# Stacks of heads built in place by SBUF-to-SBUF loads, in a graph attention and graph convolution kernel

## The chip, the cores and the metric

The kernel runs on all 8 cores of one Trainium2 chip, one of 8 batch elements on each core; no data pass between cores. The time is the device time in microseconds of the slowest core.

## The reference

Per core: `x` is 1024 nodes by 128 features, `adj` 1024 x 1024 int32. Two layers, each with a residual and a layer norm:

```
q, k, v = x @ Wq, x @ Wk, x @ Wv                     # 8 heads of 16
w   = softmax(where(adj > 0, q k^T / 4, -1e9))       # 8 x 1024 x 1024
x1  = layernorm(x + (w v) @ Wo + bo)
h   = x1 @ W^T;  e = leaky_relu(h a1 + (h a2)^T)     # 1024 x 1024
out = layernorm(x1 + softmax(where(adj > 0, e, -9e15)) @ h)
```

## The kernel before, in words

**Layout.** Scores are made transposed: a unit is a PSUM slot of 128 keys by 1024 columns, which hold 2 heads x 512 queries in the first query chunk and 4 heads x 256 in the other two. There are 64 units: 32 for the first query chunk (queries 0 to 511: 8 key tiles x 4 pairs of heads) and 16 for each of the other two. For each unit PE multiplies `kst` by `qst` (L605), ACT takes the exponential into a weights buffer (L820, 11 buffers), and DVE multiplies it by the adjacency (`mask_unit`, L1012); in units marked "m" in `MASKED_BY` PE adds the mask in PSUM instead (L610). PE later multiplies weights by values into `acc` (`context`, L630). The second layer follows chunk by chunk, its attention pieces `atts` on DVE, its matmuls at L685.

**Precision.** q and k are f32 products that are split into three bf16 parts each: part 0 is the rounded product, rest = product - part 0, part 1 is the rounded rest, part 2 = rest - part 1. A score is the sum of six products of parts, which is one matmul with 96 rows of contraction: a stack holds, for each head, six blocks of 16 rows. `KPART` and `QPART` say which part stands in which block. A 97th row holds ones (in `kst`) and minus an estimate of the largest score plus a lift (in `qst`), the "shift", made from sums of squares of part 0.

**How the stacks come about before.** The parts are laid out with the feature (head x 16) on the 128 partitions. SP sends them to DRAM (`send_part`, L433) and loads them back with the blocks on partitions (`load_stack`, L445), four heads and 512 columns at a time, three loads per stack: 48, 32 and 16 rows. The shift goes through DRAM too (L437, L451). For the first chunk and heads 0 to 3 the q stack takes another way: PE selects rows with `pick_q` (`stack_heads`, L536), and ACT and DVE copy them to `qst` with the lift (`lift_heads`, L768 and L989).

**What sets the order.** Every engine runs a list written out by hand. `Plan` orders the units and places the contexts some units behind (`CONTEXT_LAG`). `PE_AT`, `ACT_AT` and `DVE_AT` say which other job an engine does behind which unit; -1 stands for ahead of unit 0. An engine waits for semaphores in the order of its list. Slots (three, in turn) are given out in the order of `uses`; a slot is free when its last reader is done. All DMAs are issued by SP, one after the other (`sp_program`): a wait there holds all later issues.

**Jobs that the prediction names.** "xsum" sums x (L1122); "spread" copies two weights (L1115, L1117); "widest" reduces the square sums (L1094); "third" is the third part (L1003), "rest" the first subtraction (`take_first`, L996); "ceiling" makes a bf16 tile of the adjacency for the second layer (L1054); "mask" on ACT makes the tile that PE's masks need (L807); "bias" adds the bias to x (L1060); "fold" and "vsum" are small products with the second layer's weights and of the values. Raw t is the int32 adjacency of key tile t, 512 KB.

Of the kernel before, what the change touches and what calls it, by code (L numbers as in the profile page):

```python
# [19 lines left out]
ALU = mybir.AluOpType  # L20
# [8 lines left out]
ALPHA = 0.2  # L29
# [10 lines left out]
KPART = (0, 1, 2, 0, 1, 0)  # L40
QPART = (2, 1, 0, 1, 0, 0)
BLOCKS = len(KPART)

K_RUNS = ((0, 0, 3), (3, 0, 2), (5, 0, 1))
Q_RUNS = ((0, 0, 3), (3, 1, 2), (5, 2, 1))
# [5 lines left out]
HEADS = 4  # L51


MASKED_BY = ("sssmsssmsmssmsss" "ssssssssmssssmms" "ssmsssssssssmsss" "ssssmmssssssssmm")
# [6 lines left out]
    1: [("fold", 0)], 3: [("vsum", 0)], 40: [("ctx", 0)], 42: [("ctxT", 0)], 44: [("wo", 0)], 50: [("x1T", 0)],  # L61
    51: [("h", 0)], 52: [("fi", 0)], 55: [("ctx", 1)], 58: [("ctxT", 1)], 60: [("wo", 1)], 64: [("x1T", 1)],
    66: [("h", 1), ("fi", 1)],
}
ACT_AT = {
# [3 lines left out]
}  # L69
DVE_AT = {  # L70
    -1: [("xsum", 0), ("spread", 0), ("widest", 0), ("third_q", 1)], 0: [("usq", 0)], 1: [("third_k", 1)],
    2: [("lengths", 0)], 6: [("ceiling3", 0)], 7: [("ceiling2", 0)], 10: [("ceiling0", 0)], 15: [("ceiling5", 0)],
    17: [("ceiling6", 0)], 21: [("ceiling1", 0)], 27: [("ceiling7", 0)], 28: [("too_far", 0)], 34: [("bias", 0)],
    38: [("div", 0), ("ceiling4", 0)], 42: [("y", 0), ("stats", 0)], 43: [("norm", 0), ("needed", 0)],
# [7 lines left out]
CONTEXT_LAG = [[6, 6], [6, 6], [7, 6]]  # L82
# [17 lines left out]
class Plan:  # L100


    def __init__(self, tiles, heads, unit_cols):
# [3 lines left out]
        for c, (lo, hi) in enumerate(CHUNKS):  # L107
# [6 lines left out]
            if c == 0:  # L114

                turns.sort(key=lambda turn: (turn[0] // 2, turn[1] // HEADS))
# [13 lines left out]
        for u in range(max(after) + 1):  # L130
            if u < UNITS:
# [6 lines left out]
        uses = [("job", use) for use in (("k", 0), ("q", 0), ("heads", 0), ("heads", 1), ("cc", 0))]  # L138
        uses += [(kind, what) for kind, what in self.steps
                 if kind == "unit" or kind == "job" and what[0] not in ("fold", "vsum")]  # L140
# [10 lines left out]
def build_fast(nc, sems, needed, needed_made, out_done, x, xT, adjT, Wq, Wk, Wv, Wo, bo, W, a, out):  # L151
# [14 lines left out]
    BUFFERS = 11  # L166
# [16 lines left out]
    with ExitStack() as ctx:  # L183
# [14 lines left out]
        zeros = sb("zeros", [128, HALF], BF16)  # L198
        headsum = sb("headsum", [128, VW], BF16)
        pick_q_flat = sb("pick_q", [128, HG * 4 * SROWS], BF16)  # L200
        pick_q = pick_q_flat[:].rearrange("p (h i r) -> p h i r", h=HG, i=4)
        lift_row = sb("lift_row", [SROWS, 1], F32)
# [79 lines left out]
        partmem = atts[:, 2:T].rearrange("p t n -> p (t n)")  # L282
        rest = [partmem[:, s * N:(s + 1) * N] for s in range(2)]
        parts = [partmem[:, (2 + 2 * s) * N:(4 + 2 * s) * N].bitcast(BF16)[:, 0:3 * N].rearrange("p (i n) -> p i n", i=3)
                 for s in range(2)]
        squares = [partmem[:, (2 + 2 * s) * N:(4 + 2 * s) * N].bitcast(BF16)[:, 3 * N:4 * N] for s in range(2)]

        scratch = [nc.dram_tensor(f"{n}_scratch", [H, 3, HD, N], BF16, kind="Internal").ap() for n in "qk"]
        shift_scratch = nc.dram_tensor("shift_scratch", [H, N], BF16, kind="Internal").ap()
# [3 lines left out]
        JOBS = ["q", "k", "heads", "cc", "v", "vsum", "ctx", "ctxT", "wo", "x1T", "h", "fi", "out"]  # L293
        full = {j: sem(f"{j}_full") for j in ["unit", *JOBS]}
        taken = {j: sem(f"{j}_taken") for j in JOBS if j not in ("q", "k", "heads", "out")}
# [5 lines left out]
        picks_made = sem("picks_made")  # L301
        heads_made = [sem(f"heads{i}_made") for i in range(HG // 2)]
# [51 lines left out]

        def free_for(use):
# [1549 lines left out]
```

## Time and profile before

| | |
|---|---|
| time, median of 3 runs | 134.38 us (133.66 to 136.7) |
| the profiled execution | 133.92 us |
| its span on the slowest core, number 7 | 132.2 us (all cores: 127.2 to 132.2) |
| busy share of PE, DVE, ACT, POOL | 86%, 80%, 65%, 15% |
| chain that ended last: PE, DVE, ACT, DMA | 40%, 19%, 12%, 7% |
| instructions | 2438 |
| DMA | 10.54 MB, mean 80 GB/s |

Busy shares are of the span of that one core. "Idle before" is the time an engine stood ahead of an instruction, with what ended it. A group of the page is named by line, engine, operation and tile. `atts` in the head is the memory of the later attention pieces, which the parts use first: a subtraction with target `atts` at L996 or L1003 is a rest or a third part.

### The profile page before, as it was taken

Reading aid. Unit: us, or ns where it says so; the run is one execution under the profiler, and the core shown is the slowest. Engines: PE = TensorE matmul, PEld = TensorE weight load, DVE = VectorE, ACT = ScalarE, POOL = GpSimd, SP = SyncE. Lnnn points to the kernel's source line nnn. Section 1 sums busy time; section 2 is a strip of 40 time slices with the busy share of each in tenths; the row PEclk is TensorE's granted clock in tenths of the full one; section 3 lists DMA queues with packets and bytes.
Section 4 is the critical chain, followed back from the end, with each engine's and each line's share of the span. In section 5 each row is a group of like instructions: output and inputs, shape, how many; then the busy total and the mean of one; then the engine's idle time right before and its main releaser. Section 6 shows DMA issues by size and latency. Waiting matters only on the chain.

```text
span 132.2 us, 2438 instructions; the slowest of 8 cores (127.2 to 132.2 us)
## 1 busy us (share of the span) xinstructions
PE 113.7 (86%) x894; PEld 62.5 (47%) x894; DVE 106.0 (80%) x184; ACT 86.5 (65%) x125; POOL 20.5 (15%) x34
## 2 busy tenths in 40 slices
PE   6897975899999999999967998989999799989500
PEld 6642453522222222253725744754664399889500
DVE  4028494899897999997899979999979976797930
ACT  4227558989999999999984699597974311300070
POOL 6908600010000000000000050000040002440230
PEclk9999999999999999999999999999999999999965
DMA  2643567954589439700000000000000000000014
GB/s 37 185 175 95 184 188 179 265 214 92 129 240 397 152 85 160 201 2 0 5 0 0 0 5 0 0 0 5 0 0 7 0 0 0 7 0 0 5 45 129
DMA packets 9343, 10.54 MB, mean 80 GB/s; under 512 B 1177, under 2 KB 8038, under 8 KB 9326
## 3 DMA queue, kind: packets, MB, share of 16 engines
q1 hardware_dynamic: 9326, 10.32, 28.0%
q8 instruction: 9, 0.15, 0.6%
q14 instruction: 8, 0.07, 0.2%
HBM read 8.40 MB, written 1.92 MB: 78 GB/s over the span
## 4 chain that ended last, share of the span: by engine, by line
PE 40%; DVE 19%; ACT 12%; issue 10%; DMA 7%; POOL 5%; SPq 2%; ACTq 1%; POOLq 0%; DVEq 0%
PE acc L630 11%; DVE weights L1012 10%; PE slot L605 9%; ACT weights L820 8%; PE slot L685 5%; DMA qst<-q_scratch 4%; DMA xT_sb<-in_xT 3%; PE slot L519 3%; PE slot L610 3%; PE slot L536 2%; DVE atts L1003 2%; PE slot L670 2%; DVE stats L1042 2%; SPq L445 2%; POOL rstd L944 1%
## 5 line engine op out<-in xcount | busy, mean ns | idle before, releaser
L820 ACT ACTIVATE weights<-slot 128x1024 f32<-128x1024 f32 x64 | 62.3, 1034 | 7.9 <-PE slot L605 4.9
L1012 DVE SCALAR_TENSOR_TENSOR weights<-raw,weights 128x1024 f32<-128x1024 int32 x51 | 59.7, 1217 | 2.5 <-ACT weights L820 2.4
L605 PE MATMUL slot<-qst,kst 97*128 97x256 bf16 (+1 forms) x192 | 38.6, 309 | 3.6 <-DMA kst<-k_scratch 2.4
L630 PE MATMUL acc<-weights,vst 128*17 128x256 f32 (+1 forms) x384 | 34.0, 454 | 0.5 <-DVE weights L1012 0.4
L605 PEld LDWEIGHTS slot<-qst,kst 97*128 97x128 bf16 x192 | 16.8, 98 | 28.3 <-ACT weights L820 12.4
L944 POOL TENSOR_TENSOR rstd<-vareps,minus_half 128x2 f32<-128x2 f32 (+1 forms) x3 | 4.2, 1413 | 77.7 <-DVE vareps L1049 77.7
L685 PE MATMUL slot<-hst,atts 128*128 128x129 f32 x128 | 15.5, 276 | 0.0
L685 PEld LDWEIGHTS slot<-hst,atts 128*128 128x128 f32 x128 | 14.9, 192 | 0.3 <-issue 0.2
L630 PEld LDWEIGHTS acc<-weights,vst 128*17 128x17 f32 x384 | 7.9, 96 | 13.9 <-issue 5.8
L1087 DVE SCALAR_TENSOR_TENSOR atts<-query_exp,key_floor,ceiling 128x256 f32<-128x256 f32 (+2 forms) x20 | 12.0, 654 | 0.0
L610 PE MATMUL slot<-nonedge,minus 128*128 128x256 bf16 (+1 forms) x38 | 10.9, 313 | 0.1
L899 ACT ACTIVATE ctxn<-x,offset,rstd 128x128 f32<-128x128 f32 x6 | 2.4, 480 | 12.1 <-POOL offset L971 12.1
L996 DVE TENSOR_TENSOR atts<-slot,atts 128x512 f32<-128x512 f32 x4 | 2.7, 684 | 6.7 <-ACT atts L775 6.7
L1054 DVE TENSOR_SCALAR ceiling<-raw 128x1024 bf16<-128x1024 int32 x8 | 5.4, 685 | 0.7 <-DMA raw<-in_adjT 0.7
L807 ACT ACTIVATE nonedge<-raw,cutoff 128x1024 bf16<-128x1024 int32 x4 | 4.7, 1165 | 1.4 <-DMA raw<-in_adjT 1.4
L939 POOL TENSOR_TENSOR atts<-atts 128x512 bf16<-128x512 bf16 x4 | 4.9, 1260 | 3.8 <-ACT atts L775 3.8
L775 ACT ACTIVATE atts<-slot 128x512 bf16<-128x512 f32 x4 | 2.3, 591 | 4.8 <-PE slot L519 4.8
L706 PE MATMUL acc<-ones 128*128 128x128 f32 x18 | 4.2, 430 | 1.1 <-POOL ones L913 1.1
L610 PEld LDWEIGHTS slot<-nonedge,minus 128*128 128x128 bf16 x38 | 3.7, 98 | 2.3 <-ACT nonedge L807 0.6
L536 PE MATMUL slot<-atts,pick_q 128*97 128x512 bf16 x16 | 3.8, 382 | 1.0 <-DVE atts L1003 1.0
L854 ACT ACTIVATE xT_sb<-slot 128x256 f32<-128x256 f32 (+1 forms) x3 | 1.4, 455 | 4.7 <-PE slot L663 4.7
L706 PEld LDWEIGHTS acc<-ones 128*128 128x128 f32 x18 | 3.9, 330 | 1.1 <-POOL ones L913 1.1
(126 smaller groups left out, 103.0 us busy)
## 6 DMA issues: line engine op xcount, KB each, us to landing
raw<-in_adjT SPq DMA_DIRECT2D x8, 512.0 KB, 6.6
k_scratch<-atts SPq DMA_DIRECT2D x6, 128.0 KB
kst<-k_scratch SPq DMA_DIRECT2D x4, 192.0 KB, 3.4
qst<-q_scratch SPq DMA_DIRECT2D x3, 192.0 KB, 4.1
xT_sb<-in_xT SPq DMA_DIRECT2D x2, 256.0 KB, 4.4
kst<-k_scratch SPq DMA_DIRECT2D x4, 128.0 KB, 3.5
x_sb<-in_x SPq DMA_DIRECT2D x1, 512.0 KB, 11.0
qst<-q_scratch SPq DMA_DIRECT2D x3, 128.0 KB, 4.2
```

Of the source, the lines that this page charges most:

```text
L536: mm = pe.matmul(ps[0:SROWS, n * HALF:(n + 1) * HALF], pick_q[:, 2 * i + n, at], (squares[0] if at == 3 else parts[0][:, at])[:, 0:HALF], ...
L605: mm = pe.matmul(ps[:, i * w:(i + 1) * w], kst[:, h0 + i, t * 128:(t + 1) * 128], qst[:, h0 + i, cols_of[c]], start=True, stop=not by_pe)
L610: mm = pe.matmul(ps[:, i * w:(i + 1) * w], minus[:], nonedge[:, MASK_TILES.index(t), cols_of[c]], start=False, stop=True)
L630: mm = pe.matmul(acc[VW * i:VW * i + HD + 1, g * HALF:g * HALF + w], vst[:, t, g * HG + i], weights[:, u % BUFFERS, at:at + w], start=(t = ...
L685: mm = pe.matmul(out_place[k], atts[:, j, k * 128:(k + 1) * 128], hst[:, j], start=lead not in banks_begun, stop=(j == T - 1 and k == last))
L706: pe.matmul(acc[:, 0:128], ones[:], ones[:], **kw)
L820: act.activation(weights[:, u % BUFFERS], place(("unit", u))[:], ACT.Exp, scale=SCALE).then_inc(exp_done, 1)
L939: pool.tensor_tensor(squares[s][:, cols], p0, p0, ALU.mult).then_inc(squares_made[s], 1)
L944: pool.tensor_tensor(rstd[:, tt], vareps[:, tt], minus_half[:, tt], ALU.pow).then_inc(rstd_made, 1)
L1012: dve.scalar_tensor_tensor(out=to, in0=raw[:, t, cols_of[c]].unsqueeze(1).to_broadcast([128, per, w]), scalar=0.0, in1=to, op0=ALU.is_gt, ...
L1054: dve.tensor_scalar(ceiling[:, t], raw[:, t], 0, CEILING, ALU.is_gt, ALU.mult).then_inc(ceiling_made[t], 1)
L1087: dve.scalar_tensor_tensor(out=atts[:, j, lo:hi], in0=query_exp[:, lo:hi], scalar=key_floor[:, j:j + 1], in1=ceiling[:, j, lo:hi], op0=ALU ...
```

## The change

The six blocks are now made in place: `parts` holds 6 blocks instead of 3 parts (in the memory of `atts`), ACT writes each part once, and DVE copies it into its other blocks (`copy_part`). One DMA per head then takes 16 partitions x 6 blocks to the 96 rows of the stack, from SBUF to SBUF (`load_pair`, two heads, one semaphore). Heads 0 to 3 are loaded by halves of 512 columns, heads 4 to 7 for all 1024 columns in one DMA each. Both stacks have the rows in the order (dimension, block), and `KPART`, `QPART` pair the same parts in another order. The shift is made by halves and loaded straight from SBUF. Selection matmuls, lifts and scratch tensors are gone. The squares move from POOL to DVE. The square sums go to `acc`; one of four is made ahead of the values, the others behind unit 1. `BUFFERS` goes from 11 to 12. The first 16 units take key tiles 0 to 3 (heads 0 to 3, then 4 to 7) instead of two tiles at a time. PE's warm-up is two matmuls of 512 columns and two of 128 instead of nine of 128, and three more of 512 (`FILLERS`) stand behind the values. The lists of jobs and `MASKED_BY` are new: 12 units instead of 13 are masked by PE.

```
-KPART = (0, 1, 2, 0, 1, 0)
-QPART = (2, 1, 0, 1, 0, 0)
+KPART = (0, 0, 0, 1, 1, 2)
+QPART = (0, 1, 2, 0, 1, 0)
-MASKED_BY = ("sssmsssmsmssmsss" "ssssssssmssssmms" "ssmsssssssssmsss" "ssssmmssssssssmm")
+MASKED_BY = ("sssmsssssmsmssms" "ssssmsmsssssssms" "sssmssssssssssss" "ssssmmssssssssmm")
 PE_AT = {
-    1: [("fold", 0)], 3: [("vsum", 0)], 40: [("ctx", 0)], 42: [("ctxT", 0)], 44: [("wo", 0)],
+    1: [("cc", 0)], 6: [("fold", 0)], 10: [("vsum", 0)], 40: [("ctx", 0)], 42: [("ctxT", 0)], 43: [("wo", 0)],
...
 ACT_AT = {
-    -1: [("mask1", 0), ("v", 0)], 1: [("folded", 0)], 6: [("mask2", 0)], 21: [("mask6", 0)], 27: [("mask7", 0)],
+    1: [("shift", 0), ("mask1", 0)], 6: [("folded", 0)], 7: [("mask2", 0)], 13: [("mask6", 0)], 28: [("mask7", 0)],
...
 DVE_AT = {
-    -1: [("xsum", 0), ("spread", 0), ("widest", 0), ("third_q", 1)], 0: [("usq", 0)], 1: [("third_k", 1)],
-    2: [("lengths", 0)], 6: [("ceiling3", 0)], 7: [("ceiling2", 0)], 10: [("ceiling0", 0)], 15: [("ceiling5", 0)],
-    17: [("ceiling6", 0)], 21: [("ceiling1", 0)], 27: [("ceiling7", 0)], 28: [("too_far", 0)], 34: [("bias", 0)],
...
-    58: [("norm", 1)], 61: [("h", 1)], 62: [("att1", 1), ("att5", 1)], 63: [("att2", 1), ("att4", 1)],
+    1: [("widest", 0)], 2: [("xsum", 0)], 3: [("spread", 0)], 7: [("usq", 0), ("ceiling2", 0)],
+    8: [("lengths", 0)], 11: [("ceiling0", 0), ("ceiling3", 0), ("ceiling6", 0)], 14: [("ceiling5", 0)],
+    21: [("ceiling1", 0)], 22: [("too_far", 0)], 25: [("ceiling7", 0)], 28: [("bias", 0)],
...
+    58: [("norm", 1)], 61: [("h", 1)], 63: [("att2", 1), ("att4", 1), ("att5", 1)], 64: [("att2", 0), ("att3", 1)],
+    66: [("att1", 1)], 67: [("att3", 0)], 68: [("att0", 1)],
...
-                turns.sort(key=lambda turn: (turn[0] // 2, turn[1] // HEADS))
+                turns.sort(key=lambda turn: (turn[0] // FIRST_TILES, turn[1] // HEADS, turn[0] // 2, turn[1]))
...
+            def load_pair(s, i, c):
+                stack = (qst, kst)[s]
+                cols = halves[c] if i < HG // 2 else slice(0, N)
+                sp.wait_ge(blocks_made[s], c + 1 if i < HG // 2 else 2)
+                for h in (2 * i, 2 * i + 1):
+                    sp.dma_start(stack[0:KROWS, h, cols], parts[s][h * HD:(h + 1) * HD, :, cols]).then_inc(stack_in[s, i, c], 16)
...
             load_raw(0)
             load_raw(1)
+            load_pair(1, 0, 0)
+            load_pair(0, 0, 0)
             load_shift(0)
+            load_pair(1, 1, 0)
+            load_pair(0, 1, 0)
+            load_pair(1, 2, 0)
+            load_pair(1, 3, 0)
             load_raw(2)
+            load_pair(0, 2, 0)
             load_raw(3)
+            load_pair(0, 3, 0)
+            load_raw(4)
+            load_pair(1, 0, 1)
+            load_pair(1, 1, 1)
+            load_raw(5)
+            load_raw(6)
             load_shift(1)
+            for i in range(HG // 2):
+                load_pair(0, i, 1)
+            load_raw(7)
+            load_x()
...
             take_first(1, 0)
+            copy_part(1, 0, 0)
             take_first(0, 0)
+            square(0, 0)
             third_part(1, 0)
+            copy_part(0, 0, 0)
             third_part(0, 0)
             take_first(1, 1)
             take_first(0, 1)
-            lift_heads(1)
+            square(0, 1)
+            square(1, 0)
+            square(1, 1)
+            copy_part(1, 1, 0)
+            third_part(1, 1)
+            copy_part(0, 1, 0)
+            third_part(0, 1)
```

In `load_pair` and `copy_part` the first argument is 1 for k and 0 for q. `third_part` ends with the copy of part 1. ACT's list in the head becomes: the four first parts and two second parts, the first shift, the copy of the values, the other two second parts. Its exp of unit 11, which is the first to write the buffer that held k's rest, waits for the last k blocks.

## Rows read from the trace of the kernel before

**Rows 1.** The cores: span and mean granted TensorE clock.

```profile
core 7: 132.2 us, clock 0.979
```

**Rows 2.** The page, busy time by engine.

```profile
PE 113.7 (86%) x894; PEld 62.5 (47%) x894; DVE 106.0 (80%) x184; ACT 86.5 (65%) x125; POOL 20.5 (15%) x34
```

**Rows 3.** The chain of waits: start, duration in us, what.

```profile
17.11 1.11 ACT negshift L787
...
20.91 5.37 DMA qst<-q_scratch
```

**Rows 4.** Exponentials of line 820, on core 7, then core 5.

```profile
L820 ACT ACTIVATE weights<-slot x64: 1017/1024/1120, 22.1 to 98.7; 128x1024 f32<-128x1024 f32 x64
...
L820 ACT ACTIVATE weights<-slot x64: 1016/1026/1126, 18.5 to 94.0; 128x1024 f32<-128x1024 f32 x64
```

**Rows 5.** Timeline of the first unit: start, duration in us, engine, line, operation.

```profile
21.46 1.02 PE L605 MATMUL slot<-qst,kst 97*128 97x512 bf16 x4 [2.44 <-DMA kst<-k_scratch]
...
22.09 1.94 ACT L820 ACTIVATE weights<-slot 128x1024 f32<-128x1024 f32 x2 [0.37 <-PE slot L605]
...
23.21 1.22 DVE L1012 SCALAR_TENSOR_TENSOR weights<-raw,weights 128x1024 f32<-128x1024 int32 x1 [1.79 <-ACT weights L820]
```

**Rows 6.** Timeline at 35 to 46 us.

```profile
35.69 9.75 ACT L820 ACTIVATE weights<-slot 128x1024 f32<-128x1024 f32 x10 [0.26 <-PE slot L610]
...
37.73 3.50 DVE L1012 SCALAR_TENSOR_TENSOR weights<-raw,weights 128x1024 f32<-128x1024 int32 x3
```

**Rows 7.** Waits of DVE, 21 to 105 us: total, times, longest.

```profile
DVE weights L1012 <- ACT weights L820: 2.4, 2, 1.8
DVE x L1064 <- POOL rstd L944: 1.5, 2, 0.9
DVE x_sb L1060 <- DMA bo_all<-in_bo: 1.2, 1, 1.2
DVE ceiling L1054 <- DMA raw<-in_adjT: 0.7, 1, 0.7
```

**Rows 8.** Timeline of the head, then the page's ceiling group.

```profile
8.57 0.69 DVE L996 TENSOR_TENSOR atts<-slot,atts 128x512 f32<-128x512 f32 x1 [5.67 <-ACT atts L775]
...
10.28 0.69 DVE L996 TENSOR_TENSOR atts<-slot,atts 128x512 f32<-128x512 f32 x1 [1.01 <-ACT atts L775]
...
10.87 1.02 PE L519 MATMUL slot<-xT_sb,wq 128*128 128x512 f32 x2
...
10.89 2.55 DVE L1003 TENSOR_TENSOR atts<-atts 128x512 bf16<-128x512 f32 x2
...
16.96 2.05 PE L574 MATMUL acc<-wv,xT_sb 128*128 128x128 f32 x16
...
17.74 1.21 DVE L1122 TENSOR_REDUCE xsum<-xT_sb 128x1 f32<-128x1024 f32 x1
...
18.99 0.22 DVE L1117 COPY wvpad<-wv 128x128 f32<-128x128 f32 x1
...
19.13 1.21 DVE L1094 TENSOR_REDUCE widest<-slot 64x1 f32<-64x1024 f32 x1
...
L1054 DVE TENSOR_SCALAR ceiling<-raw 128x1024 bf16<-128x1024 int32 x8 | 5.4, 685 | 0.7 <-DMA raw<-in_adjT 0.7
```

**Rows 9.** DMA issues at 1, 18.5 to 19.5 us: size, us to landing.

```profile
wk<-in_Wk SPq DMA_DIRECT2D x1, 64.0 KB, 2.2
...
kst<-k_scratch SPq DMA_DIRECT2D x1, 192.0 KB, 3.2
kst<-k_scratch SPq DMA_DIRECT2D x1, 128.0 KB, 3.0
...
kst<-k_scratch SPq DMA_DIRECT2D x1, 64.0 KB, 5.5
```

**Rows 10.** Windows: busy by engine (instructions), clock granted, DMA share, GB/s.

```profile
20.00:25.00 5.00, 3.48 (x20) 1.86 (x20) 2.78 (x7) 4.63 (x11) 0.00 (x0) 1.00 0.91 193
...
40.00:45.00 5.00, 5.00 (x33) 1.05 (x34) 4.29 (x6) 4.97 (x6) 0.00 (x0) 1.00 0.80 316
```

More of the change, by code:

```diff
@@ L136, in __init__ @@
         self.contexts_to = {key: i + 1 for i, key in enumerate(contexts)}
-        uses = [("job", use) for use in (("k", 0), ("q", 0), ("heads", 0), ("heads", 1), ("cc", 0))]
-        uses += [(kind, what) for kind, what in self.steps
-                 if kind == "unit" or kind == "job" and what[0] not in ("fold", "vsum")]
+        uses = [("job", use) for use in (("qk", 0), ("qk", 1), ("v", 0))]
+        uses += [(kind, what) for kind, what in self.steps if kind == "unit" or kind == "job" and what[0] != "cc"]
         uses += [("job", ("tail", i)) for i in range(3)]
@@ L566, in fold_second_layer @@
-                pe.matmul(acc[:, 386:387], dencol[:].rearrange("p h w -> p (h w)"), ones[:, 0:1], **kw).then_inc(setup_mm, 1)
+                ps = place(("job", ("fold", 0)))
+                pe.transpose(ps[:, 0:D], w_of[:], ident[:])
+                pe.matmul(ps[:, D:D + 2], w_of[:], acol[:], **kw)
+                pe.matmul(ps[:, 256:256 + D], w_of[:], awide[:], **kw).then_inc(full["fold"], 1)
             def values():
@@ L704, in pe_program @@
             pe.wait_ge(pool_step, 1)
-            for _ in range(9):
+            clear(0)
+            clear(1)
+            for _ in range(2):
                 pe.matmul(acc[:, 0:128], ones[:], ones[:], **kw)
@@ L710, in pe_program @@
                 project("q", 0, c)
[L711 to L713 removed]
+            square_sums(0, 0)
             values()
+            for _ in range(FILLERS):
+                clear(1)
             for kind, what in plan.steps:
@@ L754, in act_program @@
         def act_program(act):
-            def make_picks():
-                act.wait_ge(pool_step, 6)
-                dims = ident[:, 0:HG * HD].rearrange("p (h d) -> p h d", h=HG)
-                for b in range(BLOCKS):
-                    block = slice(b * HD, (b + 1) * HD)
-                    act.activation(pick_q[:, :, 2 - QPART[b], block], dims, ACT.Copy)
-                act.activation(pick_q[:, :, 3, KROWS], headsum[:, 0:HG], ACT.Copy, scale=-1.0).then_inc(picks_made, 1)
-            def lift_heads(i):
-                act.wait_ge(full["heads"], i + 1)
-                act.wait_ge(dve_consts, 1)
-                act.activation(qst[0:SROWS, 2 * i:2 * i + 2, 0:HALF], place(("job", ("heads", i)))[0:SROWS].rearrange("p (h n) -> p h n", h=2),
-                               ACT.Identity, bias=lift_row[:]).then_inc(heads_made[i], 1)
@@ L782, in second_part, with make_shift @@
-                act.activation(parts[s][:, 1, cols], rest[s][:, cols], ACT.Copy).then_inc(parts_made[s], 1)
-            def make_shift():
-                act.wait_ge(full["cc"], 4)
-                act.activation(negshift[:], place(("job", ("cc", 0)))[0:H], ACT.Identity, bias=lift[:],
+                at = KPART.index(1) if s == 1 else QPART.index(1)
+                act.activation(parts[s][:, at, halves[c]], rest[s][:, halves[c]], ACT.Copy).then_inc(part1_made[s], 1)
+            def make_shift(c):
+                act.wait_ge(full["cc"], c + 1)
+                act.activation(negshift[:, halves[c]], acc[0:H, halves[c]], ACT.Identity, bias=lift[:],
@@ L797, in copy_folded @@
-                act.activation(uwide[:], acc[:, 256:256 + D], ACT.Copy, scale=1.0 - ALPHA).then_inc(setup_copied, 1)
+                act.wait_ge(full["fold"], 1)
+                ps = place(("job", ("fold", 0)))
+                act.activation(wh[:, 0:D], ps[:, 0:D], ACT.Copy)
+                act.activation(wh_tiny[:], ps[:, 0:D], ACT.Copy, scale=TINY)
+                act.activation(wh[:, D:D + 1], ps[:, D + 1:D + 2], ACT.Copy, scale=ALPHA - 1.0)
+                act.activation(wh[:, D + 1:D + 2], ps[:, D + 1:D + 2], ACT.Copy)
@@ L948, in pool_program @@
             link(pool.memset(kst[KROWS:SROWS].rearrange("o h n -> o (h n)").bitcast(F32), TWO_ONES))
-            for c in range(2):
-                square(0, c)
-                square(1, c)
+            pool.memset(uniform[0:1, 0:1], TINY * N)
             pool.wait_ge(unorm_made, 1)
```

269 lines of the change are left out of this document (95 added, 174 removed), and 7 rows, old and new, of tables (ACT_AT, DVE_AT).

## The prediction

> **What bounds the kernel now.** I read the cores first. The time is that of the slowest core, number 7, whose span is 132.2 us [rows 1]. That execution took 133.92 us, so 1.7 us lie around the span, and it is 0.46 us below the median of the runs, 134.38 us. Next the busy shares: PE 86%, DVE 80%, ACT 65% [rows 2]. No engine is full over the whole span, so I split it.
>
> The head is latency. From the projections to the first unit the chain runs over PE, ACT and DVE to the selection matmuls of L536, the square sums, the shift on ACT (1.11 us), its trip through DRAM, and ends with a stack load that lands 5.37 us after its issue [rows 3]. The first exp begins at 22.1 us on core 7 but at 18.5 us on core 5, and both need about 76 us from there to the last one [rows 4]: a slow core is mostly one whose stacks come late.
>
> From the first mask, at 23.2 us [rows 5], VectorE sets the pace, with ACT and PE close behind. A mask comes every 1.16 us (three in 3.50), an exp on ACT every 0.98 us (ten in 9.75) [rows 6]. Between 21 and 105 us DVE idles in a few places only [rows 7]: 1.8 us before its first mask, 0.6 on ACT later, 1.5 on the inverse root, 1.2 on the bias row, 0.7 on an adjacency tile. So what is put into DVE's stream costs its full duration, and an earlier first mask pays in full only if nothing is added behind it.
>
> **The change, part by part.**
>
> *Removed from the head:* the parts' trip to DRAM and back, ACT's picks, the selection matmuls, both lifts, and POOL's four squares. While POOL squared, two third parts took DVE 2.55 us, though a subtraction of that size takes 0.69 alone [rows 8]. I cost the new ones at 0.6 each, back to back.
>
> *Added on DVE:* four squares, four copies of the first part into two more blocks (1,024 bf16 numbers per partition), four of the second part into one. No bf16 copy is in the trace. The bounds for 1,024 numbers are 0.22 us, what a small copy of 128 takes, and 1.21 us, one number per cycle as in the sum of x. The nearest row is the ceiling, 1,024 numbers in 0.68 us with a 4-byte input [rows 8]; with 2 bytes on both sides I take half of it, 0.35 us, 0.2 us for one block, and 0.4 for a square.
>
> *The new head.* PE's warm-up has 1,280 columns instead of 1,152, so the projections begin with the landing of xT as now and end at 11.9 us [rows 8]. DVE: first rest 8.57 to 9.26, copy to 9.6, second rest 10.28 to 10.97, square to 11.35, third K part and copy to 12.2 (K's first half ready), copy to 12.5, third Q part and copy to 13.3 (Q's ready); then two rests to 14.4, three squares to 15.6, K's second half at 16.6, Q's at 17.8. SP issues at 0.45 us each: K pair 0 at 12.2, Q pair 0 at 13.3, the shift at 14.2. From issue to landing the rows have 2.2 us (64 KB with nothing ahead) to 5.5 us [rows 9]; SP's queue is nearly empty then, so I take 2.6: all is there at about 16.8 us (16.4 to 19.7). The shift waits for one square sum only, at 12.1, and ACT has made it by 13.2. PE does the values (1,024 f32 columns, 2.05 us [rows 8]) until 14.2 and then three fillers of 512 such columns, 1.02 us each, until 17.3. So the fillers cover the landing with 0.5 us to spare, and unit 0 starts at 17.3. From PE's start to the first exp it is 0.63 us and from there to the mask 1.12 [rows 5]: first mask at 19.0 us, 4.2 earlier. DVE is free for it from 17.8.
>
> *Moved into DVE's stream.* The widest score (1.21 us and 0.3 for its small steps), the sum of x (1.21) and the two spreads (0.22 each, overlapped) [rows 8] now run where DVE waits for the stacks. In the new order they stand behind units 1, 2 and 3, ahead of masks: +3.0. The last third part of K leaves the stream: -0.65. DVE masks 52 units instead of 51: +1.16. One attention piece goes behind the last normalisation: -0.35. Together +3.1. On ACT the second shift (half of today's 1.11) and the first adjacency mask (1.15) come behind unit 1; they are covered by the 3.0 us of DVE's own jobs in the same stretch. PE has one masked unit less, and its square sums, fold and vsum move by under 1 us and stay covered by ACT. The twelfth buffer costs nothing.
>
> *Waits that go.* The bias is due at unit 28 instead of 34, but its inputs come with less ahead of them; with the waits on ACT and on the tile, 2.5 us of [rows 7] go.
>
> *A wait that comes.* SP now issues the four whole-width K loads (heads 4 to 7, 192 KB each) ahead of raw 2, two Q loads ahead of raw 3, two ahead of raw 4. The new order has tiles 2 and 3 at units 4 and 5: after three masks and the 3.0 us of jobs DVE wants raw 2 at 25.5 us, raw 3 at 26.7. From 40 to 45 us, with raw tiles in flight, the DMA engines moved 316 GB/s at a share of 0.80 [rows 10], so a full queue passes a tile of 512 KB in 1.3 us. With T the time of one whole head in the queue, data flow from 18.3 us and 0.5 to complete, raw 3 lands at 21.4 + 6T. T is at least the issue, 0.45. The nearest rows say that narrow transfers are slow: a 64 KB load on 16 partitions, issued 0.48 us behind one of 128 KB on 32, landed 3.0 us later [rows 9], so the far end for 192 KB is 9 us. That holds completion and strangers; from 20 to 25 us, when the stacks were loaded, the engines were 91% busy at 193 GB/s [rows 10], or 1.0 us for 192 KB. I take 1.2, near the busy rate, since these loads read 16 partitions each: raw 3 at 28.6, a stall of 2.0 us. Q pairs 2 and 3 land about when PE wants them, at units 8 and 10.
>
> **Sum.** -4.2 + 3.1 - 2.5 + 2.0 = -1.6 us, so 133.92 - 1.6 = **132.3 us**. The part behind 105 us has the same work. If PE rather than DVE sets the end of the stream, part of the 1.16 is hidden: bounds -0.5 to +1.
>
> **Rivals.** *Stacks cheap (129 to 131.3, say 130).* With T at 0.8 or less the stall of 2.0 is gone and 130.3 is left. For it: the wide 128 and 192 KB loads land in 3.0 to 3.2 us with others ahead of them [rows 9], the new ones have 2 KB rows, and nothing goes through DRAM. Chance 0.32.
>
> *The stack loads starve the masks (136 to 142, say 139).* Its place is SP's queue from 17 to 36 us: DVE stands ahead of the masks of units 4 and 5 and of ceiling 6, and ACT ahead of mask 6, on tiles queued behind the 16-partition loads. With T = 2.0, twice the busy rate, raw 3 lands at 33.4, and with the half-width loads late by 2.5 in the same way at 36: a stall of 9 instead of 2, 139.3 us. From a stall of 3.6 us, T = 1.5, the kernel is slower than before. For it: the landings of the narrow loads; against it: no stores to DRAM compete, and raw 1 is out of the way early. Chance 0.24.
>
> The Trainium skill, SBUF — State Buffer, section Door 1: The DMA port swizzle, speaks for this rival: bandwidth depends on how many of the 16 ports a transfer's partitions reach, and 16 neighbouring partitions reach four. By its port width and count a head of 192 KB would take an estimated 1.8 us. The late 64 KB landing agrees with it in direction.
>
> *Copies slow (134 to 136, say 135).* At one number per cycle, copies and squares add some 5 us to DVE's head, of which about 3 reach the first mask. Chance 0.08.
>
> The forecast's own case, 131.3 to 133.7, has 0.36.
>
> **How the numbers follow.** Two per cent, about what a measurement of this kernel can tell from no change, lies below 131.7 and above 137.1. Faster: 0.32 of the cheap case and 0.08 of the forecast's lower edge, 0.40. Slower: 0.19 of the starved case. Within: 0.28 + 0.08 + 0.05 = 0.41. The range leaves out a tenth at each end: 129.2 to 138.5.
>
> **What would show it.** First exp at 17.5 to 18.5 us on every core; first mask near 19; copies near 0.35 us; 52 masks; the widest score and the sum of x between the first masks; DVE waiting for raw tiles between 25 and 40 us, 2 us in all. If these waits pass 4 us, or the first mask comes after 21, I am wrong on the slow side; if they are absent and the last mask ends by 99 us, on the fast side.

## The result: slower, and the profile after

The changed kernel takes 141.87 us (median of 4 runs, 141.39 to 142.8). The kernel before, run beside it, took 134.06 us. The ratio is 1.058, with a 95% interval of 1.05 to 1.066: 7.8 us slower. The forecast was 132.3 us in a range that ended at 138.5. In some executions of most of the kernels here the cores of one die or of both show a granted clock near 0.8 and take 8 us or more longer; the times compared below are of executions without that, and where a run had only one such execution it stands without an interval.

All cores have become slower, and the granted clock is lower on all of them. Core spans and clocks of the kernel after, its slowest core and its fastest:

```profile
core 1: 140.2 us, clock 0.915
...
core 6: 135.5 us, clock 0.940
```

The page of core 1, busy time by engine:

```profile
PE 119.5 (85%) x868; PEld 60.6 (43%) x868; DVE 107.3 (77%) x192; ACT 84.2 (60%) x118; POOL 15.8 (11%) x30
```

DVE and ACT have about the work of before [rows 2]; PE is busy 5.8 us longer with 26 matmuls fewer: the same 192 score and 384 context matmuls took 72.6 us before (L605, L630) and 79.1 now (L566, L592), at a lower granted clock. So the 8 us are waiting, and a slower clock behind the waiting. The head is not where they are. Timeline of the kernel after, the first unit:

```profile
16.01 1.02 PE L566 MATMUL slot<-qst,kst 97*128 97x512 bf16 x4 [1.08 <-DMA qst<-negshift]
...
16.64 1.94 ACT L770 ACTIVATE weights<-slot 128x1024 f32<-128x1024 f32 x2 [2.19 <-PE slot L566]
...
17.77 2.36 DVE L959 SCALAR_TENSOR_TENSOR weights<-raw,weights 128x1024 f32<-128x1024 int32 x2 [1.43 <-ACT weights L770]
```

The same three rows stood at 21.46, 22.09 and 23.21 us [rows 5]: the stream starts 5.4 us earlier. Then it loses all of that and more. I counted the exponentials in both timelines (line 820 before on core 7, line 770 after on core 1) and took the start of some of them:

| start of the exp of unit | before, core 7 | after, core 1 | gained (-) or lost in this stretch |
|---|---|---|---|
| 0 | 22.1 | 16.6 | -5.5 |
| 11 | 34.4 | 39.0 | +10.1 |
| 31 | 56.0 | 61.1 | +0.4 |
| 36 | 61.5 | 70.0 | +3.5 |
| 63 | 98.7 | 106.5 | -0.8 |
| end of the span | 132.2 | 140.2 | +0.3 |

Two places hold the whole loss. The first lies between 20 and 39 us. All waits of DVE over 1.5 us between 17 and 115 us (total, times, longest):

```profile
DVE weights L959 <- ACT weights L770: 7.1, 6, 2.7
DVE weights L959 <- DMA raw<-in_adjT: 5.4, 2, 3.0
DVE rden L973 <- PE slot L611: 1.8, 2, 1.4
```

And PE's largest, between 17 and 60 us:

```profile
PE slot L566 <- DMA qst<-atts: 5.4, 3, 2.2
```

Timeline of the kernel after in that stretch. SPq is SyncE issuing DMAs; L424 is `load_pair`, L416 an adjacency tile, L566 the scores, L592 the contexts, L546 and L549 the value sums (`vsum`):

```profile
16.72 3.89 SPq L424 DMA_DIRECT2D kst<-atts  x4
20.65 0.96 SPq L416 DMA_DIRECT2D raw<-in_adjT  x1
21.66 1.61 SPq L424 DMA_DIRECT2D qst<-atts  x2
23.31 1.44 SPq L416 DMA_DIRECT2D raw<-in_adjT  x1
24.79 1.79 SPq L424 DMA_DIRECT2D qst<-atts  x2
...
26.02 1.05 PE L592 MATMUL acc<-weights,vst 128*17 128x512 f32 x8
...
27.29 1.23 DVE L959 SCALAR_TENSOR_TENSOR weights<-raw,weights 128x1024 f32<-128x1024 int32 x1 [3.02 <-DMA raw<-in_adjT]
...
28.96 0.82 PE L566 MATMUL slot<-qst,kst 97*128 97x512 bf16 x3 [1.89 <-DMA qst<-atts]
...
30.91 3.50 DVE L959 SCALAR_TENSOR_TENSOR weights<-raw,weights 128x1024 f32<-128x1024 int32 x3 [2.39 <-DMA raw<-in_adjT]
...
32.59 1.04 PE L566 MATMUL slot<-qst,kst 97*128 97x512 bf16 x2 [2.15 <-DMA qst<-atts]
...
33.55 1.91 PE L592 MATMUL acc<-weights,vst 128*17 128x512 f32 x8
...
34.32 0.15 DVE L1074 TENSOR_TENSOR usq<-ucol 128x2 f32<-128x2 f32 x1
...
35.40 0.59 PE L546 MATMUL slot<-usq,ones 128*128 128x2 f32 x2
...
36.27 0.99 PE L549 MATMUL slot<-xsum,wvpad 128*128 128x1 f32 x4
...
39.03 1.94 ACT L770 ACTIVATE weights<-slot 128x1024 f32<-128x1024 f32 x2 [4.34 <-PE slot L571]
```

Read it from the top. The four K loads of heads 4 to 7 (192 KB each) take SyncE 3.89 us to issue, so raw 2 is issued at 20.65 and raw 3 from 23.31. DVE stands idle for raw 2 until 27.29 and for raw 3 until 30.91. The Q pairs 2 and 3 stand behind those tiles, and PE waits for them until 28.96 and 32.59 (4.0 of its 5.4 us; the other 1.3 are for pair 1). From 33.55 on PE does not wait at all, and is slow: eight context matmuls take 1.91 us, against 1.05 at 26.02. The value sums stand in its stream ahead of unit 11, and unit 11's exp starts at 39.03, after 4.34 us in which ACT had nothing. `usq`, their input from DVE, was made at 34.32 to 34.47, before PE came to them at 35.40, so it held nothing up; on the other seven cores it was ready 0.6 us or more ahead of PE too. The windows of the kernel after (busy by engine with instructions, granted clock, DMA share, GB/s) add what the idling did to PE:

```profile
25.00:30.00 5.00, 3.11 (x20) 1.22 (x21) 1.23 (x1) 3.20 (x10) 0.00 (x0) 1.00 1.02 266
30.00:35.00 5.00, 2.85 (x12) 0.29 (x10) 4.09 (x6) 2.56 (x3) 0.00 (x0) 0.60 1.06 267
35.00:40.00 5.00, 5.00 (x22) 2.60 (x22) 3.88 (x8) 0.97 (x2) 0.56 (x1) 0.50 1.03 295
```

The DMA engines are full in all three. DVE worked 1.23 us of 5 in the first. PE, which had idled 1.9 of 5 us there and 2.2 in the next, was granted 0.60 and then 0.50, its 1.2 GHz level, just when it had a backlog: 22 matmuls fill five microseconds.

The second place is a single idle stretch of ACT. Timeline of the kernel after, core 1; the SPq rows are the flag that decides whether the exact path runs (128 numbers of 4 bytes to DRAM, then back as one row):

```profile
54.24 0.33 SPq L469 DMA_DIRECT2D flag_scratch<-too_far  x1
...
68.50 1.02 ACT L770 ACTIVATE weights<-slot 128x1024 f32<-128x1024 f32 x1 [3.58 <-remote]
...
68.38 0.26 SPq L471 DMA_DIRECT2D too_far_row<-flag_scratch  x1
```

"Remote" means that nothing recorded on this core released it. Seven of the eight cores have such a stretch, 3.2 to 4.4 us long and ending between 66.4 and 68.5 us. Core 6, the fastest, has none with that label, but the same exp (unit 35) waits 1.66 us there, which the profile puts down to PE. The stretch does not end with the flag's DMA: on core 1 the two coincide, but on cores 2, 4 and 7 the second DMA was issued at 59.70, 60.55 and 58.15 us, 7 to 8 us before ACT went on. The kernel before has no such stretch: the longest wait of ACT there on core 7 is 1.92 us, behind a wait of PE for DVE.

### The profile page after: what moved, and what is told of

Read it like the earlier page. It is cut to its first block, busy times and chain, and to the rows that moved or that the text cites. A ratio compares the mean times of both kernels' runs of the same rounds, so it can differ in the third digit from the quotient of the medians.

```text
span 140.2 us, 2376 instructions; the slowest of 8 cores (135.5 to 140.2 us)
## 1 busy us (share of the span) xinstructions
PE 119.5 (85%) x868; PEld 60.6 (43%) x868; DVE 107.3 (77%) x192; ACT 84.2 (60%) x118; POOL 15.8 (11%) x30
## 4 chain that ended last, share of the span: by engine, by line
PE 36%; DVE 15%; ACT 12%; issue 11%; SPq 10%; DMA 5%; POOL 4%; another core or an unknown queue 3%; ACTq 0%; POOLq 0%; DVEq 0%
PE acc L592 10%; ACT weights L770 9%; SPq L424 8%; PE slot L566 7%; DVE weights L959 7%; PE slot L647 5%; DMA qst<-atts 5%; PE acc L508 3%; DVE stats L989 2%; PE slot L632 2%; SPq L416 2%; PE slot L571 2%; PE slot L635 1%; ACT ctxn L848 1%
## 5 line engine op out<-in xcount | busy, mean ns | idle before, releaser
L770 ACT ACTIVATE weights<-slot 128x1024 f32<-128x1024 f32 x64 | 62.2, 1029 | 20.4 <-PE slot L566 9.7
L959 DVE SCALAR_TENSOR_TENSOR weights<-raw,weights 128x1024 f32<-128x1024 int32 x52 | 61.2, 1219 | 12.6 <-ACT weights L770 7.1
L566 PE MATMUL slot<-qst,kst 97*128 97x256 bf16 (+1 forms) x192 | 41.7, 334 | 9.5 <-DMA qst<-atts 5.4
L592 PE MATMUL acc<-weights,vst 128*17 128x256 f32 (+1 forms) x384 | 37.4, 489 | 0.3 <-DVE weights L959 0.2
L566 PEld LDWEIGHTS slot<-qst,kst 97*128 97x128 bf16 x192 | 17.7, 103 | 35.9 <-ACT weights L770 12.4
L647 PE MATMUL slot<-hst,atts 128*128 128x129 f32 x128 | 15.5, 276 | 0.0
L592 PEld LDWEIGHTS acc<-weights,vst 128*17 128x17 f32 x384 | 7.9, 99 | 16.1 <-issue 8.2
L508 PE MATMUL acc<-ones 128*128 128x512 f32 x10 | 6.5, 795 | 1.1 <-POOL ones L862 1.1
L933 DVE TENSOR_TENSOR weights<-slot,atts 128x512 f32<-128x512 f32 x2 | 1.4, 688 | 6.4 <-ACT atts L722 6.4
L780 ACT ACTIVATE ctxT<-acc,vbias 128x256 f32<-128x256 f32 (+1 forms) x6 | 3.2, 544 | 1.9 <-PE acc L592 1.9
L892 POOL TENSOR_TENSOR uroot<-unorm,half 128x1 f32<-128x1 f32 x1 | 0.6, 564 | 31.0 <-DVE denbias L1081 31.0
L508 PEld LDWEIGHTS acc<-ones 128*128 128x128 f32 x10 | 2.2, 244 | 3.0 <-issue 2.0
```

Of the source, the lines that this page charges most:

```text
L508: pe.matmul(acc[:, halves[c]].rearrange("p (i n) -> p i n", n=128), ones[:], ones[:].unsqueeze(1).to_broadcast([128, HALF // 128, 128]), **kw)
L566: mm = pe.matmul(ps[:, i * w:(i + 1) * w], kst[:, h0 + i, t * 128:(t + 1) * 128], qst[:, h0 + i, cols_of[c]], start=True, stop=not by_pe)
L592: mm = pe.matmul(acc[VW * i:VW * i + HD + 1, g * HALF:g * HALF + w], vst[:, t, g * HG + i], weights[:, u % BUFFERS, at:at + w], start=(t = ...
L647: mm = pe.matmul(out_place[k], atts[:, j, k * 128:(k + 1) * 128], hst[:, j], start=lead not in banks_begun, stop=(j == T - 1 and k == last))
L770: act.activation(weights[:, u % BUFFERS], place(("unit", u))[:], ACT.Exp, scale=SCALE).then_inc(exp_done, 1)
L959: dve.scalar_tensor_tensor(out=to, in0=raw[:, t, cols_of[c]].unsqueeze(1).to_broadcast([128, per, w]), scalar=0.0, in1=to, op0=ALU.is_gt, ...
```

## The experiments

Line numbers of these kernels differ by a few from the changed kernel's. Where a time rests on one or two executions, I lean on single cores of the profile. "Unit 11" is the start of its exp behind the first exp: 12.3 us before (core 7; 11.6 to 15.4 over the cores), 22.4 after (core 1; 20.6 to 22.4).

**1. Heads 4 to 7 by halves** (`e1_halves`). The wide loads are undone, all else stays:

```
-                cols = halves[c] if i < HG // 2 else slice(0, N)
-                sp.wait_ge(blocks_made[s], c + 1 if i < HG // 2 else 2)
+                cols = halves[c]
+                sp.wait_ge(blocks_made[s], c + 1)
...
             load_pair(1, 1, 1)
+            load_pair(1, 2, 1)
+            load_pair(1, 3, 1)
```

> The changed kernel, but heads 4 to 7 are loaded by halves of 512 columns like heads 0 to 3; the second halves come behind those of heads 0 to 3. Queue theory (raw tiles 2 and 3 are late because 1.1 MB of stack loads stand ahead of them in SP's queue, only half of which units 8 to 15 need): raw 3 lands about 3 us earlier, DVE's 5.4 us of waits on raw tiles shrink to 2 or less, the time falls from 141.9 to 136 to 139 us. Rival (the number of DMAs and SP's issue time of 0.6 to 1.0 us each is what counts): eight more issues, no gain or 1 to 2 us slower.

Measured: 134.77 us, and 136.94 in a second execution, beside 134.07 of the kernel before on the same chip: 5 to 7 us of the loss are gone. Unit 11 comes at 15.6 to 15.9. Timeline of core 1, the slowest, and then DVE's waits there:

```profile
16.62 2.46 SPq L423 DMA_DIRECT2D kst<-atts  x4
...
26.83 3.50 DVE L962 SCALAR_TENSOR_TENSOR weights<-raw,weights 128x1024 f32<-128x1024 int32 x3 [1.49 <-DMA raw<-in_adjT]
```

```profile
DVE ceiling L1004 <- DMA raw<-in_adjT: 2.6, 1, 2.6
DVE weights L962 <- DMA raw<-in_adjT: 1.5, 1, 1.5
```

Four half loads take 2.46 us in the queue against 3.89, and raw 3 is in use at 26.83 instead of 30.91. The bytes moved to the second halves now make a later tile late (ceiling, 2.6), so DVE's waits for tiles are 4.1 us here, not the 2 or less expected. The remote stall was left on one core only, so this run alone doesn't divide the 7 us between the two places.

**2. Adjacency tiles first** (`e2_raws_first`): raw 2 and 3 go ahead of the K pairs 2 and 3, wide loads kept.

> The changed kernel with raw tiles 2 and 3 issued ahead of the four whole-width K loads, nothing else. Queue theory: both raw waits of DVE (3.0 and 2.4 us) vanish, the Q pairs 2 and 3 land later by the two tiles (2 to 4 us) and PE waits longer for units 8 and 10; 137 to 141 us. If the raw waits are the main part: near 137. Rival (total bytes in the queue up to unit 11 decide, whatever their order): 142, no change.

Measured: 138.42 us in one execution, some 3.5 below the changed kernel. The masks' waits for raw tiles vanish, but unit 11 is still at 16.4 to 22.0: PE waits for the stacks, and the next tile is late, as DVE's row of core 3 says:

```profile
DVE ceiling L1001 <- DMA raw<-in_adjT: 3.2, 1, 3.2
```

Reordering a full queue moves the wait; half of the loss stays.

**3. Flag at unit 34** (`e3_flag_late`): `("too_far", 0)` from unit 22 to 34 in DVE's list.

> The changed kernel with the flag of the fast path (too_far) made at unit 34 instead of 22, so that its DMA of 128 four-byte rows, 14 us long, is issued some 12 us later. Theory: ScalarE's idle time of 3.6 us at 65 us ends with the landing of that DMA because ScalarE's instructions are fetched through the same DMA engine; it goes, the time falls by 2.5 to 3.6 us to 138.3 to 139.4. Rival (ScalarE waits there for contexts or for PE): nothing changes, 141.9.

Measured: 149.2 to 151.7 us, with four or more cores at a clock of 0.80 or less each time, so the time says nothing on this edit. Cores 2 and 7 of the profile, with no stall, had spans of 133.6 and 134.6. The place of the stall is the result. Core 1:

```profile
70.47 0.33 SPq L469 DMA_DIRECT2D flag_scratch<-too_far  x1
...
85.12 0.69 DVE L981 TENSOR_TENSOR ctxn<-slot,x_sb 128x512 f32<-128x512 f32 x1 [3.82 <-remote]
85.18 5.70 ACT L770 ACTIVATE weights<-slot 128x1024 f32<-128x1024 f32 x6 [4.20 <-remote]
```

It has moved with the flag from 66 to 68 us to 81 to 85 us, on four cores, and holds DVE too. That the move alone would win 3 us was not shown.

**4. Heads on every eighth partition** (`e4_spread_heads`). The columns of Wq and Wk are permuted on DVE, so that a head's 16 rows lie 8 partitions apart:

```
-    parts[s][h * HD:(h + 1) * HD, :, cols]
+    parts[s][h:128:H, :, cols]
```

> The changed kernel with the columns of Wq and Wk permuted on arrival (two copies on DVE while it is idle), so that a head's 16 dimensions lie on every eighth partition instead of 16 neighbouring ones; each stack load has the same bytes, packets and targets. Theory (the loads are slow because 16 neighbouring source partitions share few DMA ports): the 2 KB packets, 84 to 260 ns now, come near 84, raw 3 lands 2 to 4 us earlier, the time falls to 136 to 139 us. Rival (SBUF-to-SBUF rows or the issue bind, not the place of the source): no change, 141 to 142.

Measured: 140.23 us in one execution, 1.6 below the changed kernel, and 141.95 and 142.59 in two others, no lower than it, so a gain in time is not shown. Windows of its core 0, where the stacks load and where raw 2 and 3 are due:

```profile
15.00:20.00 5.00, 2.38 (x10) 0.65 (x10) 3.83 (x8) 3.57 (x5) 0.00 (x0) 1.00 0.65 159
30.00:35.00 5.00, 3.96 (x20) 2.28 (x22) 4.46 (x9) 1.03 (x1) 0.33 (x1) 0.75 1.07 317
```

The changed kernel moved 128 GB/s at a share of 0.79 from 15 to 20 us, and 267 from 30 to 35. So the neighbouring partitions do cost DMA time. DVE's waits for raw tiles fall from 5.4 us (4.4 to 6.2 over the cores) to 3.5 (2.8 to 4.4). But this is the smaller part: unit 11 comes at 17.3 to 21.1, and on four cores the first exp starts at 18.0 to 18.1 us, later than on any core of the changed kernel. The Trainium skill, SBUF — State Buffer, section Door 1: The DMA port swizzle, says that DMA bandwidth depends on how many of the 16 SBUF ports the partitions reach. The rates of 128 and 159 GB/s agree with it in direction.

**5. No flag DMAs** (`f1_no_flag_dma`): the two DMAs are gone, and DVE takes the flag of partition 0 alone, which leaves 127 partitions out of the decision.

> The changed kernel without the two DMAs of the flag (128 rows of 4 bytes to DRAM, and back as one row); the flag of the first partition alone decides, so the kernel leaves out the gathering of the other 127. Theory (the idle 3.2 to 4.4 us of ScalarE on seven of eight cores, 12 to 16 us behind that DMA's issue, come from it): the idle time is gone on all cores, 3.5 us faster, 138.3 us. Rival (it comes with ScalarE's place in its program and would be there without the DMA): same stall, 141.9.

Measured: 137.13 us in one execution, 4.7 below the changed kernel. No core has the remote stall. Cores 2 to 7 of the profile, with a clock of 0.928 or more, end at 133.4 to 136.3 us, and units 31 to 36 take 5.1 us on each of them, against 6.9 to 9.7 in the changed kernel. The first place stays, as DVE's row of core 6 says, with unit 11 at 22.7:

```profile
DVE weights L956 <- DMA raw<-in_adjT: 5.8, 2, 3.2
```

The rival, a stall that comes with ScalarE's place in its program, is out: that program is the same here. The two causes are thus separate.

**6. Halves, with the jobs eased** (`f2_halves_tuned`): the halves; raw 2 and raw 3 each ahead of the loads that they stood behind; `vsum` at PE's unit 14 instead of 10, `lengths` at 13, ceiling 6 at 17, the mask of tile 6 at 16.

> The kernel by halves of e1_halves, with raw 2 ahead of the second K pairs and raw 3 ahead of the second Q pairs, ceiling 6 at unit 17 and mask 6 at unit 16 (DVE waited 2.6 us and ACT 2.0 us for raw 6 there), vsum at PE's unit 14 and its readers at DVE's 13. Queue theory: waits on raw tiles under 1 us in all, waits of ACT on PE under 6 us; the span of an undisturbed core falls from 130.5 to 126 to 128 us, the time to 130 to 132, below both kernels. Rival (the queue is full until 42 us whatever the order, so the wait only moves): 134 to 135.

Measured: 136.69 us (135.59 to 137.26; ratio 1.015, 0.973 to 1.056), not the 130 to 132 hoped for. Unit 11 is at 14.0 to 15.5 on most cores: the first place is nearly mended. But six cores have the stall, now 3.3 to 5.2 us (on core 1 with the label "issue" in place of "remote"). Core 6, which has none, ends at 127.9 us. The DVE waits of core 3:

```profile
DVE weights L962 <- ACT weights L773: 8.2, 9, 2.7
...
DVE weights L962 <- DMA raw<-in_adjT: 0.5, 1, 0.5
```

**7. Experiments 6 and 4 together** (`f3_halves_spread`).

> f2_halves_tuned with a head on every eighth partition, as in e4_spread_heads. If the place of the source still costs queue time: 1 to 2 us below f2_halves_tuned. If by halves the loads come early enough anyhow: the same within 0.5 us.

Inconclusive: 144.4 to 146.2 us, each with four or more cores at a clock near 0.81. The other cores of the profile end at 127.7 to 131.7 us, no better than core 6 of experiment 6.

**8. Only the value sums later** (`f4_vsum_late`): the changed kernel with `vsum` at 14 and `lengths` at 13.

> The changed kernel, whole-width loads and all, with vsum at PE's unit 14 instead of 10 and its readers on DVE at 13 instead of 8. Theory (PE stands before vsum, which needs a product that DVE makes behind masks that wait for raw 3, and that holds unit 11; PE's clock falls meanwhile): unit 11's exp comes 3 to 4 us earlier; the time falls by 2 to 4 us to 138 to 140. Rival (DVE and the loads set the pace there, PE has slack): within 1 us of 141.9.

Measured: 140.87 us (ratio 1.048, 1.029 to 1.067), 1 us below the changed kernel, which the two intervals do not tell from nothing; unit 11 at 20.1 to 21.0. The value sums ahead of unit 11 were hardly a cause: with them out of the way, the tiles and the Q pairs hold the stream almost as long.

**9 to 11. The flag by a matmul.** One matmul against `ones` sums the 128 flags into the free half of the first context transpose (PE's job at unit 42), ACT copies one number out, and no DMA is left:

```
+                        pe.wait_ge(too_far_made, 1)
+                        pe.matmul(ps[:, HALF:HALF + 1], ones[:], too_far[:], **kw)
...
-            sp.dma_start(flag_scratch.rearrange("o h -> h o"), too_far[:]).then_inc(flags_out, 16)
-            sp.wait_ge(flags_out, 16)
-            sp.dma_start(too_far_row[:], flag_scratch).then_inc(flags_in, 16)
```

It went into the halves of experiment 1 (`g1_halves_pe_flag`), into the kernel before (`g2_before_pe_flag`), and into experiment 6 (`g3_tuned_pe_flag`).

> The halves kernel, and the range flag summed over its 128 partitions by one matmul into the free half of the first chunk's context transpose, copied by ScalarE, in place of the two DMAs of 128 times 4 bytes. If the wide loads and the flag DMA are the two causes of the loss and do not overlap: 134.8 less what the flag cost there. The halves kernel had the 3.2 us stall on one core of eight alone, so that is 0 to 3 us: 132 to 134.8, 133.5 as a guess. If the flag DMA costs nothing once the queue is eased: 134.8. ScalarE's idle put down to a remote releaser is gone on all cores.

> A control: the kernel before, with the same flag by matmul and no other edit. In its profile no long idle of ScalarE stands behind the flag DMA. So no difference from before, within 0.5 us, if the stall comes only with the changed kernel's place of the flag in the queues; 1 us or more faster, if the flag DMA costs the kernel before something too. This is also the base against which the in-place blocks have to be measured once the flag is out of the way.

> The halves with the eased order of jobs, and the flag by matmul. In that kernel six cores had the stall of 3.3 to 5.2 us, and the core without it took 127.9. If the stall was the whole of what kept it at 135.6: 131 to 132, and 2 us or more below the kernel before. If other waits of the second half bound it: 134 to 135.

Measured, beside 136.7 us of the kernel before on this chip: 133.89, 134.1 to 134.4 (ratio 0.987, 0.975 to 0.998), and 130.5 to 131.1 (ratio 0.955, 0.946 to 0.964). No core of the three has a remote stall behind 40 us. So the flag cost the kernel before about 1%, which can barely be told from nothing, and the tuned halves much more (1.015 against 0.955, on two chips, and the first of these is uncertain by 4%). With it gone, the tuned kernel beats both. Against the kernel before with the same flag (134.1 to 134.4) it is 2.6% faster. That is the worth of the in-place blocks together with the new order of jobs and the other small edits of the change; no run parts them, and the kernel before had no such easing. Its slowest core is core 1, 128.7 us; DVE's waits there up to 110 us begin:

```profile
DVE weights L963 <- ACT weights L772: 4.1, 6, 1.3
DVE x L1015 <- POOL rstd L889: 1.2, 2, 0.6
```

No wait for an adjacency tile is left.

**12. The tuned kernel again** (`h1_tuned_again`), on another chip.

> The kernel with halves, eased order of jobs and flag by matmul once more, in more rounds and beside another set of runs of the kernel before. If its lead over the kernel before (ratio 0.955) was real: 130 to 131.5, ratio 0.96 to 0.98. If it came from slow runs of the kernel before on that chip: ratio near 1.

Measured: 130.21 and 130.75 us, ratio 0.961 (0.954 to 0.969). Four more executions, with no core below a clock of 0.93, took 132.2 to 133.3, beside 135.56 as the median of the kernel before. So the lead holds, at 2.5 to 4%.

**13. The tuned kernel with the wide loads put back** (`h2_tuned_wide`), beside it on the same chip:

```
-                cols = halves[c]
+                cols = halves[c] if i < HG // 2 else slice(0, N)
```

> The same kernel with one thing put back: heads 4 to 7 loaded for all 1024 columns in one DMA each, as in the change; order of jobs, raws ahead of the later K pairs and flag by matmul as in the tuned one. If the doubled bytes in SP's queue are what costs: unit 11 at 19 or later behind the first exp against 14.3, and 135 to 137. If the flag and the order of jobs were the whole cause: 131, as the tuned one.

With it, as in the change, the second halves of these loads are gone and the first ones wait for both halves of the blocks.

Measured: 134.86 us (133.99 to 136.76 in ten executions), ratio 0.995 (0.990 to 0.999). Against the tuned kernel's 0.961 the width by itself costs 3.5%, 4.5 us, with no flag DMA, value sums late and the tiles moved forward; against the median of all six executions of the tuned kernel, 132.2, it costs 2.7. Unit 11 is at 16.2 to 20.4 us (19 or more had been expected, which core 7 alone shows) against 13.7 to 15.8. Timeline of core 0:

```profile
19.28 4.05 SPq L424 DMA_DIRECT2D kst<-atts  x4
...
24.43 4.58 SPq L424 DMA_DIRECT2D qst<-atts  x4
...
29.75 3.50 DVE L960 SCALAR_TENSOR_TENSOR weights<-raw,weights 128x1024 f32<-128x1024 int32 x3 [2.45 <-DMA raw<-in_adjT]
```

## Why the prediction was wrong

**What bounds the kernel: held, outside the two places.** DVE's stream with ACT and PE close behind, and the start of the stream as a pure offset, is what both profiles show there: from unit 36 to the end the two kernels differ by 0.5 us.

**The head: right in kind, too small in size.** The term was -4.2 us and measured -5.4 (first mask 17.77 against 23.21). Copies of 1,024 bf16 numbers took 0.42 us, not 0.35; squares 0.42, third parts 0.69. The first exp was at 16.64 (15.4 to 16.7 over the cores), earlier than the 17.5 to 18.5 I gave as a sign.

**Jobs moved into DVE's stream, +3.1: their durations were right, the sum could not be seen.** The widest score and the sum of x took 1.21 us each, there are 52 masks, as forecast. But DVE had so much idle time around them that they hardly set anything. With half-width loads unit 11 still came 15.6 to 15.9 us behind the first exp, against 12.3 on core 7 before. The 3.1 us would fit that rest; no run takes the jobs out.

**"A wait that comes", +2.0: this is the step that failed.** Three errors lie in it.

First, the tiles in the queue. T, a wide head's time in the queue, was priced at 1.2 us, and that was near: the four K heads landed at 20.56, 21.78, 22.69 and 23.67, the last where my working has it (18.3 + 0.5 + 4 x 1.2 = 23.6). But a tile of 512 KB was priced at 1.3 us by the bandwidth of a row with no stack loads in it. From 23.67 to raw 3's landing at 30.89 two tiles and three Q heads landed, 7.2 us, where I had 5.0 for two tiles and two Q heads; the windows moved 211 to 267 GB/s and not 316. A tile landed 6.6 and 7.6 us behind its issue, and the third Q head, issued behind raw 3, landed ahead of it. Raw 3 was used at 30.9 instead of 28.6, and DVE's waits for raw tiles were 5.4 us instead of 2.0. By my own sign, "if these waits pass 4 us", that is wrong on the slow side.

Second, I wrote that Q pairs 2 and 3 land about when PE wants them; PE waited 4.0 us for them.

Third, and most of the size: I ended the count at DVE's stall, and gave PE's waits and PE's clock no price. PE got its last Q pair at 32.59 and, having idled, was granted 0.60 and 0.50 of its clock for the next 10 us, so contexts, value sums and scores held up ACT until 39.03. Between units 0 and 11 the kernel lost 10.1 us, for a stall priced at 2.0.

Experiments 1 and 13 show the width of the loads as the cause of most of it: on core 1 experiment 1 takes 6.5 us of the 10.1 away. Experiment 8 finds at most 1 us in the value sums, and 4 no more than 1.6 in the neighbouring partitions. How much the clock by itself cost no run takes apart. An estimate from the rows: if all of PE's work from 33.55 to 39.0 is slower as its contexts are (1.91 us against 1.05), it would take 3.0 us instead of 5.4, so the clock holds about 2.4 of the 10.1.

**Waits that go, -2.5:** they went, and no gain could be seen behind the larger ones.

**A step that was missing: the flag.** The diff moved `too_far` from unit 28 to 22 and I costed that at nothing. The unit-31-to-36 stretch lost 3.5 us; experiment 5 is 4.7 us faster without the DMAs, and the stall moves with them in 3 and is absent in 5 and 9 to 11. That the flag's DMAs cause it is shown; what links a DMA of 512 bytes to ScalarE is open, and so is why the kernel before, which has the same DMAs, shows no stall. The flag's first DMA was slow in itself: issued at 54.24 us, its successor, which waits for it, at 68.38. In the same stretch the windows of core 1 after, and of core 6 of experiment 5, have a 16 KB transfer that is no load of the kernel's:

```profile
62.00:63.00 1.00, 1.00 (x11) 0.13 (x8) 1.00 (x2) 1.00 (x3) 0.00 (x0) 1.00 0.19 16
...
61.00:62.00 1.00, 1.00 (x9) 0.13 (x8) 1.00 (x2) 1.00 (x3) 0.00 (x0) 1.00 0.07 16
```

It kept one of the 16 engines busy for 3.0 us (0.19 x 16) with the flag about, and 1.1 us without. The page's queue of instructions holds such blocks: 9 packets, 0.15 MB. The Trainium skill, Runtime: NRT & Kernel Launch, section Terms, says that an engine's instruction memory is refilled in blocks of 16 KiB; the sizes agree. That an engine stalls because its code comes late behind the flag's packets would fit, but it is argued and not shown, and the traces are mixed. Cores 0, 3, 5 and 7 after have the stall with a block of 0.9 to 1.2 us. The kernel before has a block of 2.2 to 3.3 us behind the flag on all eight cores, and no stall.

**The rivals.** "The stack loads starve the masks" (139, chance 0.24) named the place, the queue and the direction, and deserved more than the forecast. It came near the time partly by luck: its T was 2.0 us where about 1.0 was measured, its stall of 9 us was 1.7 times the one on DVE, and the time still came out 2.9 us above it, since what it lacked is the chain through PE and the flag. "Stacks cheap" and "copies slow" are out. In the sentence on ports, the estimate by the figure of the Trainium skill was 1.8 us per head. The landings came 0.9 to 1.2 us apart, but each head landed 3.8 to 4.7 us behind its issue with others in flight, so this spacing does not measure one load by itself and does not test the figure.

**The budget.** In the table's stretches: -5.5 head, +10.1 from unit 0 to 11 (6.5 of it with the width of the loads by experiment 1, the other 3.6 not divided by any run), +3.5 flag, the rest -0.1; together +8.0, which is the difference of the spans.

## What to carry to other kernels

When loads are made wider to save DMAs, count the bytes that nobody needs yet: here 192 KB in place of 96 in each of eight loads stood ahead of two tiles and two pairs that were due, and cost 2.7 to 4.5 us by themselves, while the same blocks with halves, tiles moved ahead, the value sums later and the flag by matmul make a kernel 2.5 to 4% faster than before. Price what shares a queue by a row in which both kinds of loads are in flight. Follow a forecast stall through to the other engines, and to PE's clock, before pricing it. A small scattered DMA off the critical path may not be free: look for idle time with no recorded releaser in the 15 us behind it, and bring 128 flags to one partition with a matmul.

## What the runs showed of the hardware

- A 4-byte-per-partition store of 128 partitions took 6.1 to 14.4 us to complete, over all kernels that have it (from its issue to that of the DMA waiting for it). On 7 of 8 cores of the changed kernel ScalarE stood still for 3.2 to 4.4 us, ending 13.9 to 15.1 us behind that issue.
- SyncE's issue of one load, a single instruction, took 0.58 us with little ahead of it, for 96 and for 192 KB alike, and up to 1.24 us for 96 KB and 1.41 for 192 KB with more ahead. Four loads of 192 KB took 3.89 us where four of 96 KB took 2.46 (experiment 1). The shares of 1.02 to 1.07 in the windows shown say the engines were full at 266 to 317 GB/s.
- Loads of one queue do not land in the order of their issue: raw 3, issued at 23.31, landed at 30.89, and a Q head issued at 24.79 landed at 30.27.
- The granted clock of PE fell to its 1.2 GHz level behind waits of PE and lasted for the backlog that followed. The tuned kernel has that once, near 20 to 25 us; the changed kernel has it again from 30 to 40 us, and a third time from 70 to 75 us, behind ACT's stall, in which PE too stood still for 3 of 5 us:

```profile
65.00:70.00 5.00, 2.05 (x16) 0.74 (x16) 3.46 (x4) 1.50 (x3) 0.00 (x0) 0.85 0.00 0
70.00:75.00 5.00, 5.00 (x27) 1.66 (x29) 3.13 (x3) 4.41 (x7) 0.00 (x0) 0.50 0.00 0
```
